# Layer-norm tiles issued one by one between the projections' output chunks, instead of in groups of four

## What was changed

Group functions are split into functions of one tile. In the query loop one ln1o tile (passes 0 and 1) and one ln1b tile now stand ahead of chunks 0, 2, 4 and 6; in the K/V loop one ln1b tile stands ahead of chunks 0, 2, 4 and 6 of K.

```diff
--- before.py
+++ after.py
@@ -318,9 +318,8 @@
                 in_=xo_d[g4 * 512:(g4 + 1) * 512, :]
                 .rearrange("(t p) d -> p t d", p=128)),
               writes=x_t[g4 * 4:(g4 + 1) * 4], dma=True)
-        def ln1b_group(tt):
-            for i in range(4):
-                t = 4 * tt + i
+        def ln1b_tile(t):
+            if True:
                 sl = t % 2
                 xa = xb_sb[:, sl * 1024:(sl + 1) * 1024]
                 la = lno_sb[:, sl * 1024:(sl + 1) * 1024]
@@ -329,7 +328,11 @@
                 ln_tile(xa, la, [xb[sl]], [lno[sl]], sl)
                 O("scalar", lambda e, t=t, la=la: e.dma_start(
                     out=ln1b_d[t * 128:(t + 1) * 128, :], in_=la),
-                  reads=[lno[sl]], writes=[ln1b_g[tt]], dma=True)
+                  reads=[lno[sl]], writes=[ln1b_g[t // 4]], dma=True)
+
+        def ln1b_group(tt):
+            for i in range(4):
+                ln1b_tile(4 * tt + i)
 
         def kv_transposes(tt):
             fs = (tt % 2) * 8
@@ -341,16 +344,18 @@
 
         load_w_bf16(wqT_d, wB_sb, wB)
 
+        def ln1o_tile(t):
+            sl = t % 2
+            xa = x_sb[:, t * 1024:(t + 1) * 1024]
+            la = lno_sb[:, sl * 1024:(sl + 1) * 1024]
+            ln_tile(xa, la, [x_t[t]], [lno[sl]], sl)
+            O("scalar", lambda e, t=t, la=la: e.dma_start(
+                out=ln1o_d[t * 128:(t + 1) * 128, :], in_=la),
+              reads=[lno[sl]], writes=[ln1o_g[t // 4]], dma=True)
+
         def ln1o_group(tt):
             for i in range(4):
-                t = 4 * tt + i
-                sl = t % 2
-                xa = x_sb[:, t * 1024:(t + 1) * 1024]
-                la = lno_sb[:, sl * 1024:(sl + 1) * 1024]
-                ln_tile(xa, la, [x_t[t]], [lno[sl]], sl)
-                O("scalar", lambda e, t=t, la=la: e.dma_start(
-                    out=ln1o_d[t * 128:(t + 1) * 128, :], in_=la),
-                  reads=[lno[sl]], writes=[ln1o_g[t // 4]], dma=True)
+                ln1o_tile(4 * tt + i)
 
         def q_transposes(tt):
             fs = (tt % 2) * 8
@@ -367,10 +372,11 @@
             q_transposes(1)
         for tt in range(TT):
             fs = (tt % 2) * 8
-            if tt + 2 < TT:
-                ln1o_group(tt + 2)
-            ln1b_group(tt)
             for qc in range(8):
+                if qc % 2 == 0:
+                    if tt + 2 < TT:
+                        ln1o_tile(4 * (tt + 2) + qc // 2)
+                    ln1b_tile(4 * tt + qc // 2)
                 pslot = qc % 2
                 pa = sc_ps[:, pslot * 512:(pslot + 1) * 512]
                 for dc in range(8):
@@ -536,9 +542,9 @@
         kv_transposes(1)
         for tt in range(S // 512):
             fs = (tt % 2) * 8
-            if tt + 4 < S // 512:
-                ln1b_group(tt + 4)
             for kc in range(8):
+                if kc % 2 == 0 and tt + 4 < S // 512:
+                    ln1b_tile(4 * (tt + 4) + kc // 2)
                 pslot = kc % 2
                 pa = sc_ps[:, pslot * 512:(pslot + 1) * 512]
                 ke = kevac_sb[:, pslot * 512:(pslot + 1) * 512]
```

## What the kernel has to compute

```python
def layer(x):
    x = x + _layernorm(attn(_layernorm(x)))     # causal, 16 heads of 64
    x = x + _layernorm(ffn(_layernorm(x)))      # W1, W2 quantized to -1, 0, 1
    return x

def proj(W):
    return (x @ W.T).reshape(B, S, NUM_HEADS, DK).transpose(0, 2, 1, 3)
q, k, v = (proj(q_heads), proj(k_heads), proj(v_heads))
```

## Baseline

| what | value |
|---|---|
| median time of 2 runs | 4087.35 us (4070.76 to 4103.94) |
| profiled execution's own time | 4063.32 us |
| its span (slowest of 8 cores) | 4061.8 us |
| spans of the 8 cores | 4039.8 to 4061.8 us |
| TensorE matmuls busy | 2541.4 us (63%) |
| VectorE busy | 764.8 us (19%) |
| ScalarE busy | 1453.1 us (36%) |
| GpSimd busy | 534.7 us (13%) |
| query stage, about 80 to 346 us | |
| K/V stage, about 376 to 1276 us | |
| in 600 to 800 us (K/V): TensorE busy | 103.90 us |
| in 600 to 800 us: granted TensorE clock | 0.78 of full |

### One profiled run, no edit

The page is one execution under the profiler, slowest core; times in us unless marked ns, Lnnn a source line. Parts: engine busy times, 40 slices in busy tenths (PEclk is TensorE's granted clock), DMA queues, the critical chain, the costliest instruction groups (busy, mean ns, idle before and its releaser), DMA issues.

```text
span 4061.8 us, 41258 instructions; the slowest of 8 cores (4039.8 to 4061.8 us)
## 1 busy us (share of the span) xinstructions
PE 2541.4 (63%) x10022; PEld 863.6 (21%) x10122; DVE 764.8 (19%) x1292; ACT 1453.1 (36%) x2401; POOL 534.7 (13%) x1428
## 2 busy tenths in 40 slices
PE   1344545545475766777577676577677757676673
PEld 0112212212132221222122212111121222232221
DVE  2310111110100122111312222322200022213121
ACT  1122111111123544666466566466676730000000
POOL 0000101101111321111111222112210010000000
PEclk9767778778798657767778787788788879999997
DMA  5433333332332332333234444244422223333334
GB/s 167 121 105 101 94 110 100 99 110 91 105 93 86 93 79 63 86 95 92 67 96 104 106 114 108 78 118 117 118 67 49 49 63 106 101 109 101 96 100 138
DMA packets 439381, 395.86 MB, mean 97 GB/s; under 512 B 308593, under 2 KB 308593, under 8 KB 439154
## 3 DMA queue, kind: packets, MB, share of 16 engines
q1 hardware_dynamic: 371058, 248.22, 24.6%
q10 hardware_dynamic: 48384, 88.10, 6.5%
q0 software_dynamic: 19712, 56.91, 4.2%
HBM read 277.51 MB, written 84.15 MB: 89 GB/s over the span
## 4 chain that ended last, share of the span: by engine, by line
PE 37%; DMA 22%; ACT 16%; issue 10%; DVE 7%; SPq 3%; POOL 3%; ACTq 1%; DVEq 0%; POOLq 0%
PE oa_ps L681 13%; ACT expT_sb L659 10%; PE sc_ps L640 8%; DMA kfm<-kevac_sb 6%; DMA w2t_sb<-wq 4%; PE oa_ps L806 4%; DMA xb_sb<-x_batch 4%; DMA w1t_sb<-wq 3%; PE sc_ps L564 3%; PE op_ps L716 3%; SPq L337 2%; POOL expT_sb L668 2%; PE sc_ps L828 2%; ACT expT_sb L653 1%; PE sc_ps L377 1%
## 5 line engine op out<-in xcount | busy, mean ns | idle before, releaser
L681 PE MATMUL oa_ps<-expT_sb,vband_sb 128*65 128x512 bf16 (+13 forms) x2560 | 838.3, 400 | 432.7 <-ACT expT_sb L659 232.9
L659 ACT ACTIVATE expT_sb<-sc_ps 128x1024 bf16<-128x1024 f32 x864 | 849.3, 1022 | 403.2 <-PE sc_ps L640 385.7
L640 PE MATMUL sc_ps<-qu_sb,kband_sb 64*128 64x512 bf16 (+13 forms) x2560 | 506.7, 404 | 77.7 <-DVE lntmp_sb L769 42.5
L546 PE MATMUL sc_ps<-fm_sb,wA_sb 128*128 128x512 bf16 x1004 | 259.3, 414 | 380.5 <-ACT kevac_sb L551 345.5
L681 PEld LDWEIGHTS oa_ps<-expT_sb,vband_sb 128*65 128x65 bf16 x2560 | 235.3, 119 | 862.5 <-issue 832.7
L668 POOL TENSOR_TENSOR expT_sb<-expT_sb,dmask_sb 128x32 bf16<-128x32 bf16 x1024 | 245.1, 253 | 724.3 <-ACT expT_sb L659 533.0
L653 ACT ACTIVATE expT_sb<-sc_ps 128x416 bf16<-128x416 f32 (+12 forms) x832 | 249.4, 356 | 246.0 <-PE sc_ps L640 237.6
L806 PE MATMUL oa_ps<-fm_sb,w1t_sb 128*128 128x512 bf16 x1003 | 249.2, 396 | 132.2 <-DMA w1t_sb<-wq 78.8
L564 PE MATMUL sc_ps<-wB_sb,fm_sb 128*128 128x512 bf16 x1003 | 240.4, 392 | 53.9 <-ACT vstage_sb L570 52.6
L640 PEld LDWEIGHTS sc_ps<-qu_sb,kband_sb 64*128 64x128 bf16 x2560 | 130.8, 96 | 567.3 <-issue 546.4
L854 ACT ACTIVATE rstd_sb<-aggr_sb,eps_sb 128x1 f32<-128x1 f32 x16 | 4.7, 294 | 679.8 <-DVE aggr_sb L852 679.8
(11 more groups left out here) (79 smaller groups left out, 1689.5 us busy)
## 6 DMA issues: line engine op xcount, KB each, us to landing
vband_sb<-vtm SPq DMA_DIRECT2D x160, 260.0 KB, 4.3
kband_sb<-kfm SPq DMA_DIRECT2D x160, 256.0 KB, 3.4
xb_sb<-x_batch SPq DMA_DIRECT2D x64, 512.0 KB, 4.7
qscr_sb<-w1T ACTq DMA_DIRECT2D x128, 256.0 KB, 4.4
qscr_sb<-w2T ACTq DMA_DIRECT2D x128, 256.0 KB, 4.2
w1t_sb<-wq SPq DMA_DIRECT2D x128, 256.0 KB, 2.6
w2t_sb<-wq SPq DMA_DIRECT2D x128, 256.0 KB, 2.6
vtm<-vstage_sb POOLq DMA_DIRECT2D x64, 260.0 KB, 2.4
```

Source lines behind the costliest of these rows:

```text
L546: O("tensor", lambda e, kc=kc, dc=dc, fs=fs, pa=pa: e.matmul(pa, wA_sb[:, dc * 1024 + kc * 128: dc * 1024 + (kc + 1) * 128], fm_sb[:, (fs ...
L640: sl=sl, qoff=qoff: e.matmul(sc_ps[:, ss * 512 + qoff:(ss + 1) * 512], kband_sb[64 * h2: 64 * h2 + 64, sl * 1024 + (kb % 8) * 128: sl * 10 ...
L659: O("scalar", lambda e, up=up: e.activation(expT_sb[:, up * 1024:(up + 1) * 1024], sc_ps[:, up * 1024:(up + 1) * 1024], AF.Exp, scale=0.12 ...
L681: sp=(kb == nkb - 1): e.matmul(oa_ps[0:65, h2 * 512 + qoff:(h2 + 1) * 512], vband_sb[:, sl * 1040 + (kb % 8) * 130 + h2 * 65: sl * 1040 + ...
```

## Expected

It took TensorE in the K/V stage as starved by ScalarE's in-order layer-norm tiles ahead of the eviction copies. 132 us there plus 30 us in the query stage, 162 us off 4087, gave 3925 us (3880 to 3985).

## Measured

Change in run time: -3.6%.

The changed kernel takes 3930.69 us (median of 11 runs, 3921.42 to 3946.96) against 4087.03 us (10 runs, 4057.09 to 4103.94). The ratio is 0.9635, with a 95% interval of 0.9608 to 0.9663: 156 us less, and well clear of 2%.

A forecast was written before the change was run, and what follows sets the result against it.

The forecast's parts named there:

- The prediction's sum: Both stages before attention: 132 us from the K/V projection plus 30 us from the query projection, 162 us off 4087.
- The first copy: K/V pass: the first eviction copy on ScalarE goes after one layer-norm tile instead of four, 11.7 us earlier.
- The three other tiles: K/V pass: they fall between copies and nearly hide, about 5 us beside two copies; 11 us saved in 12 passes.
- the copies are paced by the stores of K: K/V pass: each kfm store waits for the one before, one per 2.65 us, so two per pair take 5.3 us.
- The query stage: Query projection: the change can hide perhaps 10 us in one pass; 5 to 10 us in four passes, 30 us.
- The output slot: Query projection: two kinds of tile share one output buffer back to back, so a tile must await the other's store.
- the 4.52 us: Query stage of the kernel before: a wait of this length, where 2.8 is usual, was taken to show the store wait.
- Nothing outside the two stages: Rest of the kernel: no work removed, nothing outside the query and K/V projections changes; layer-norm results have passes to spare.
- The other side: Inserted tiles only move the stall; eight query pairs add store waits of about 4 us: 4137 us; over 2% slower, 0.02.

## Review

### Why the prediction was right

The prediction said 3925 us (3880 to 3985); it measured 3930.69. The main cause of the outcome is the order of work on ScalarE. Before, four layer-norm tiles stood ahead of the first copy of a chunk out of PSUM. TensorE had both PSUM slots full and waited, 26 to 28 us in each of 12 K/V passes. With one tile ahead of that copy the wait is 14 to 17 us. With the change in the K/V loop alone the kernel took 3969.33 us against 4094.6, with the change in the query loop alone 4062.48.

The medians of the kernel before and of the changed kernel differ by more than the change gives. Taken by the cores of the dies at the usual granted clock (0.79 to 0.82 of full), the K/V part gives 102 us (4049 to 3948), the query part 29 and the whole 131 (4049 to 3919). The prediction's sum was 162 us. So the mechanism was right and the time lies in the range, but that the forecast came within 6 us of the median is in part luck: the sum was some 30 us too high, nearly all of it in the K/V stage, and the medians are 25 us further apart than the cores at one clock.

Point by point:

- The first copy was to leave 11.7 us earlier. It did: TensorE's wait at that place fell from 27.2 to 15.1 us in the mean of the twelve passes on core 0, 12.1 us.
- The three other tiles were to hide nearly, for 11 us a pass and 132 us in all. This size was too high. A pass got 7.7 to 9.5 us shorter (62.1 to 52.9 us on core 0) and the stage 87 to 117 us, 104 in the mean of the eight cores. What is missing on core 0 is in the train of eight K stores, 18.9 us before and 21.7 after. With the loads of the third and fourth tile left out it was 19.2 us and the pass 2.7 us shorter: the change put these two 512 KB loads beside the stores, each of which waits for the one before it, and the first two of the eight took 3.1 and 3.6 us to land (means on core 0) instead of 2.1.
- They were to hide because the copies are paced by the stores of K. The pace was read rightly: with every K store freed from the one before it, and the four tiles still in a group, a copy follows every 1.73 us instead of 2.6 and a pass falls from 62.1 to 58.5 us. That the tiles need this pace to hide was wrong, though it cost the sum little. With the stores freed the change was worth 10.9 us a pass instead of 9.2, and the tiles lengthened the train by 0.9 us only. They find room in the time that ScalarE is idle between copies, 1.14 us per chunk; whether the pace gives them more stays open.
- The query stage was to give 5 to 10 us in each of four passes, 30 us. The sum is right: 25 to 36 us over the eight cores, 32 in the mean. The share of the passes is not: on cores 0 and 1 the two with both kinds of tile gave 3.5 to 5.5 us each, the two with one kind 9 to 12. In the former the first copy leaves 13 us sooner behind the pass before it, but then the eight copies take 21.8 us instead of 13.9 (second pass, core 1), as seven tiles stand between them.
- The output slot that the two kinds of tile now share was to cost waits for a store, and the 4.52 us that ScalarE waited in the second query pass before was the sign of it. This step was wrong: that wait was not for a slot. The fourth tile of the core's own rows was normalised at 151.1 us, and the last store out of its slot had landed at 148.5; its store was issued at 154.21, right after the third tile's store, issued at 148.66, had landed at 154.03. These four stores write one group of rows under one name, so each waits for the one before. In the changed kernel the stores of the two kinds alternate: two of one name lie some 7 us apart and have landed in 2.0 to 4.9 us, and no function or copy waits for a store there. In the two passes that have one kind only such waits are left (3.04 and 3.77 us ahead of two copies).
- Nothing outside the two stages was to change. For the whole this holds: the stages' 104 and 32 us make 136, and the dies at the usual clock show 131.
- The other side was that the tiles hide under nothing, 4137 us. With one tile first and three together behind the second copy the kernel took 3978.76 us. Even three tiles in a row lost only 3.1 us a pass, so hiding was never all or nothing.
- Granted clock: it rose from 0.80 to 0.87 of full speed in the K/V stage, but TensorE's busy time there fell by 4.9 us only. The matmuls right behind the long wait start every 0.43 us, those later in the pass every 0.22 us, in both kernels, and the former are about as many (some 130 to 155 on each core). The Trainium skill, "TensorE: Matmul & The Clock Gate", section "Part 1: The HAM clock gate", tells of two levels, 1.2 and 2.4 GHz, with idle time ahead of the lower one. The traces agree.

### What to carry to other kernels

An engine that executes in order and also empties PSUM for TensorE should not have a whole group of unrelated work ahead of the first copy. Put one unit ahead of a pair of copies and the rest into the gaps, and size the gain from the first copy's earlier start, less what the inserted work costs in the pass (here 12.1 less 2.8 us). Early release and spreading can be told apart: here one tile first and the other three together gave two thirds of the gain (6.1 of 9.2 us a pass), one tile ahead of each pair of copies all of it. When work is spread, look at what its loads now run beside; a chain of stores that wait for each other passes every delay on.

### What the runs showed of the hardware

- A K store of 128x512 bf16 (128 KB) landed 2.0 to 2.1 us after its issue when alone; the first and second of a pass took 3.1 and 3.6 us (means of twelve passes on core 0) beside two loads of 512 KB from another queue. The Trainium skill, "DMA: Bandwidth & Descriptors", section "Anatomy of one DMA — SWDGE (gpsimd) path", gives such a DMA a fixed cost of about 2.0 us, with the time for its bytes on top. The 2.0 us measured here, bytes included, is close to the fixed cost alone.
- One core's span in one execution can hide part of a gain. In the changed kernel's profiled execution core 1 spent 2012 us between the first and last score matmul of attention, against 1970 us before, at a granted clock of 0.71 instead of 0.76; core 6 spent 1961 us against 1974, at 0.77 and 0.76. No run here shows why a core is granted less, nor that the change is the cause.
